# w_proj made ternary during batch 29 and w_fc during batch 31 of an attention kernel, and their turning moved into the start of the last stage

### What is the reference?

```python
# x is (32, 64, 256), ctx is (32, 1601, 256); 16 heads of 16; hidden width 1024, rank 16
x = x + cross_attention(layernorm(x), ctx, ctx, W_Q, b_Q, W_K, b_K, W_V, b_V, W_O, b_O)
x = x + rwkv_block(layernorm(x), ...)             # token mix with a scan, then channel mix
x = x + ffn(layernorm(x), fast_b, w_fc, w_proj, u, v, gate)

def _bitlinear(x, w_latent):
    scale = clip(mean(abs(w_latent), axis=1, keepdims=True), 1e-05, None)
    tern = clip(round(w_latent / scale), -1.0, 1.0)
    w = w_latent + (tern - w_latent)
    return x @ (w * scale).T

def ffn(x, fast_b, w_fc, w_proj, u, v, gate):     # w_fc is (1024, 256), w_proj (256, 1024)
    h = _bitlinear(x, w_fc) + gate * (x @ v.T @ fast_b.T @ u.T)
    r = maximum(h, 0.0)
    return _bitlinear(r * r, w_proj)
```

### What does the change do?

The diff moves the load of w_proj ahead of the key rows of batch 30, and that of w_fc ahead of the key rows of batch 31. The ternary work is cut into ten parts a matrix, of a reduction, a scale, and two parts for each quarter of 512 columns. Those of w_proj are placed between the key uses of VectorE in the step of batch 29; those of w_fc stand in the last step behind the low-rank product, which TensorE does at tile 3 instead of tile 6. The eight turns of weights and ScalarE's eight copies of them stand in `entry` and `first` of the tail. The natural weights live in `split0`, the room of the even batches' split context and later of `hid` of stream 1, and in the last third of `ctx_w`.

```diff
...
+PREPARED = {(NB - 3, 0): [(1, 0)], (NB - 3, 1): [(1, 1), (1, 2)], (NB - 3, 2): [(1, 3)], (NB - 3, 4): [(1, 4)],
+            (NB - 3, 5): [(1, 5)], (NB - 3, 6): [(1, 6)], (NB - 3, 8): [(1, 7)], (NB - 3, 9): [(1, 8)],
+            (NB - 3, 10): [(1, 9)]}
...
         wfp = ctx_w[:, NC * HID:2 * NC * HID].rearrange("p (h d) -> p h d", h=NHC)
+        split0 = sb("split0", [P, NC * KPAD])
+        hid1 = split0[:, 0:NHC * GTOK].rearrange("p (h k) -> p h k", h=NHC)
+        third = 2 * NC * HID
+        natural = [split0[:, 0:NHC * D].rearrange("p (r n) -> p r n", n=D),
+                   ctx_w[:, third:third + NC * HID].rearrange("p (r n) -> p r n", n=HID)]
+        low = split0[0:16, NHC * D:NHC * D + HID + 17]
+        low_v = ctx_w[0:16, third + NC * HID:third + NC * HID + D]
+        prep = natural, low[:, 0:HID], low_v, low[:, HID:HID + 16], low[:, HID + 16:HID + 17]
         with ExitStack() as st2:
...
-            sem(n) for n in ("low_in", "terned", "w_turned", "w_kept", "low_ps", "low_kept"))
+        low_in, terned, low_ps, low_kept = (sem(n) for n in ("low_in", "terned", "low_ps", "low_kept"))
...
-        words = KS[0][:, :, :].rearrange("p a k -> p (a k)")[:, 0:2 * 2 * NHC * D].bitcast(F32)
-        nat = [ctx_w[:, 2 * NC * HID:2 * NC * HID + NHC * D].rearrange("p (r n) -> p r n", n=D),
-               words[:, 0:NHC * D].rearrange("p (r n) -> p r n", n=HID)]
-        tern = [words[:, NHC * D:2 * NHC * D].rearrange("p (r n) -> p r n", n=n) for r, n in shapes]
-        mean, scale, inv = ([room[:, 11, 16 * j + NHC * m:16 * j + NHC * m + r] for m, (r, n) in enumerate(shapes)]
-                            for j in range(3))
-        low_u = room[0:16, 0:4, :].rearrange("p a d -> p (a d)")
-        low_v = room[0:16, 4, :]
-        mix = room[0:16, 5:9, :].rearrange("p a d -> p (a d)")
-        fast = room[0:16, 9, 0:16]
-        gate = room[0:16, 10, 0:1]
+        nat, low_u, low_v, fast, gate = prep
+        spare = wfp[:, :, :].rearrange("p h d -> p (h d)")
+        tern = [spare[:, 512 * i:512 * i + 512] for i in range(2)]
+        mean, scale, inv = ([spare[:, 1024 + 16 * j + NHC * m:1024 + 16 * j + NHC * m + r]
+                             for m, (r, n) in enumerate(shapes)] for j in range(3))
         maxed = sem("maxed")
         scored, exped, pv_done, ones_set = sem("scored"), sem("exped"), sem("pv_done"), sem("ones_set")
...
                 load_rows(fixed(2))
-                for n in range(3, NB):
-                    if n + 2 < NB:
-                        load_ctx(fixed(n + 2))
+                for n in range(3, NB - 2):
+                    load_ctx(fixed(n + 2))
                     load_rows(fixed(n))
                 sp.wait_ge(ctx_split, NB * NG)
-                sp.dma_start(nat[0], w["w_fc"].rearrange("(r p) n -> p r n", p=P)).then_inc(nat_in[0], 16)
-                sp.wait_ge(scored, (NB - 1) * 2 * KT)
                 sp.dma_start(nat[1], w["w_proj"].rearrange("(r p) n -> p r n", p=P)).then_inc(nat_in[1], 16)
-                sp.wait_ge(pv_done, (NB - 1) * KT)
-                for dst, name in ((low_u, "u_T"), (low_v, "v"), (fast, "fast_b"), (gate, "gate")):
-                    sp.dma_start(dst, w[name]).then_inc(low_in, 16)
+                sp.dma_start(low_v, w["v"]).then_inc(low_in, 16)
                 sp.dma_start(wo[:], w["w_o"].rearrange("(c p) n -> p c n", p=P)).then_inc(first_in, 16)
                 sp.dma_start(cols[:], w["cols"]).then_inc(first_in, 16)
+                load_rows(fixed(NB - 2))
+                sp.wait_ge(in_ring["V"], (NB - 1) * COUNT["V"])
+                sp.dma_start(nat[0], w["w_fc"].rearrange("(r p) n -> p r n", p=P)).then_inc(nat_in[0], 16)
+                for dst, name in ((low_u, "u_T"), (fast, "fast_b"), (gate, "gate")):
+                    sp.dma_start(dst, w[name]).then_inc(low_in, 16)
+                load_rows(fixed(NB - 1))
                 sp.wait_ge(first_in, 32)
...
                 step(fixed(NB - 2), fixed(NB - 1), None)
                 step(fixed(NB - 1), None, None)
-                act.wait_ge(ctx_split, NB * NG)
-                for b in range(4):
-                    k, i = b // 2, b % 2
-                    act.wait_ge(turned, b + 1)
-                    act.copy(wfc[:, k, 512 * i:512 * i + 512], ring[b][:, :]).then_inc(kept, 1)
-                for b in range(4):
-                    act.wait_ge(turned, 4 + b + 1)
-                    act.copy(wfp[:, 2 * b:2 * b + 2, :],
-                             ring[b][:, :].rearrange("p (h d) -> p h d", h=2)).then_inc(kept, 1)
             @block.vector
             def _(dve):
...
-                def ternary():
-                    dve.wait_ge(pv_done, (NB - 1) * KT)
-                    done = 0
-                    for m, (r, n) in enumerate(shapes):
+                def ternary_part(m, part):
+                    r, n = shapes[m]
+                    before = 0 if m == 1 else 23
+                    if part == 0:
                         dve.wait_ge(nat_in[m], 16)
                         dve.tensor_reduce(mean[m], nat[m], AX.X, ALU.add, apply_absolute_value=True).then_inc(terned, 1)
-                        dve.wait_ge(terned, done + 1)
+                        return
+                    if part == 1:
+                        dve.wait_ge(terned, before + 1)
                         dve.tensor_scalar(scale[m], mean[m], 1.0 / n, 1e-5, ALU.mult, ALU.max).then_inc(terned, 1)
-                        dve.wait_ge(terned, done + 2)
+                        dve.wait_ge(terned, before + 2)
                         dve.reciprocal(inv[m], scale[m]).then_inc(terned, 1)
-                        dve.wait_ge(terned, done + 3)
-                        if m == 0:
-                            dve.wait_ge(scored, (NB - 1) * 2 * KT)
-                        for i in range(r):
-                            dve.tensor_scalar(tern[m][:, i, :], nat[m][:, i, :], inv[m][:, i:i + 1], -1.0,
-                                              ALU.mult, ALU.max).then_inc(terned, 1)
-                        dve.wait_ge(terned, done + 3 + r)
-                        dve.tensor_scalar(tern[m], tern[m], 1.0, MAGIC, ALU.min, ALU.add).then_inc(terned, 1)
-                        dve.wait_ge(terned, done + 4 + r)
-                        dve.scalar_tensor_tensor(tern[m], tern[m], MAGIC, nat[m], ALU.subtract,
-                                                 ALU.subtract).then_inc(terned, 1)
-                        dve.wait_ge(terned, done + 5 + r)
-                        dve.tensor_tensor(tern[m], tern[m], nat[m], ALU.add).then_inc(terned, 1)
-                        dve.wait_ge(terned, done + 6 + r)
-                        for i in range(r):
-                            dve.tensor_scalar(nat[m][:, i, :], tern[m][:, i, :], scale[m][:, i:i + 1], None,
-                                              ALU.mult).then_inc(terned, 1)
-                        done += 6 + 2 * r
+                        return
+                    q, late = divmod(part - 2, 2)
+                    own = min(n, 512)
+                    rows_here = [(q * 512 // n + i, q * 512 % n) for i in range(512 // own)]
+                    k = len(rows_here)
+                    done = before + 3 + q * (3 + 2 * k)
+                    w_all = nat[m].rearrange("p r n -> p (r n)")[:, 512 * q:512 * q + 512]
+                    u = tern[q % 2]
+                    if not late:
                         dve.wait_ge(terned, done)
-                        if m == 0:
-                            low_rank()
+                        for i, (row, at) in enumerate(rows_here):
+                            dve.tensor_scalar(u[:, own * i:own * i + own], nat[m][:, row, at:at + own],
+                                              inv[m][:, row:row + 1], -1.0, ALU.mult, ALU.max).then_inc(terned, 1)
+                        dve.wait_ge(terned, done + k)
+                        dve.tensor_scalar(u, u, 1.0, MAGIC, ALU.min, ALU.add).then_inc(terned, 1)
+                        return
+                    dve.wait_ge(terned, done + k + 1)
+                    dve.scalar_tensor_tensor(u, u, MAGIC, w_all, ALU.subtract, ALU.subtract).then_inc(terned, 1)
+                    dve.wait_ge(terned, done + k + 2)
+                    dve.tensor_tensor(u, u, w_all, ALU.add).then_inc(terned, 1)
+                    dve.wait_ge(terned, done + k + 3)
+                    for i, (row, at) in enumerate(rows_here):
+                        dve.tensor_scalar(nat[m][:, row, at:at + own], u[:, own * i:own * i + own],
+                                          scale[m][:, row:row + 1], None, ALU.mult).then_inc(terned, 1)
                 def low_rank():
                     dve.wait_ge(low_in, 16 * 4)
                     for i in range(2):
                         dve.wait_ge(low_ps, i + 1)
-                        dve.tensor_scalar(mix[:, 512 * i:512 * i + 512], ring[i][0:16, :], gate, None,
+                        dve.tensor_scalar(low_u[:, 512 * i:512 * i + 512], ring[i][0:16, :], gate, None,
```

(118 more changed lines are left out.)

### What did one profiled run look like?

One profiled execution on the slowest core, in us unless ns is written; L12 is line 12 of the kernel. 1 busy time (PEld: TensorE's weight loads), 2 busy tenths in 40 slices (PEclk: granted clock), 3 DMA queues, 4 the chain that ended last, 5 costly groups with the idle time before them and its releaser, 6 DMA issues. The chain is left out here.

```text
span 1640.8 us, 54137 instructions
## 1 busy us (share of the span) xinstructions
PE 1545.2 (94%) x23612; PEld 1146.0 (70%) x23612; DVE 1047.4 (64%) x2140; ACT 964.9 (59%) x1713; POOL 282.1 (17%) x229
## 2 busy tenths in 40 slices
PE   5989999999999999999999999999997489999997
PEld 3557777776767777777776777777775378888886
DVE  5476666666666666666666666666667656666651
ACT  3456666666666666666666666666653345545442
POOL 4441111122211111112221111111100101111100
PEclk9989999999999999999999999999998789999998
DMA  6434444444444444444544444444331200000000
GB/s 204 141 112 120 117 115 120 113 109 141 108 105 105 118 117 115 118 112 112 137 113 105 105 115 116 116 118 118 70 88 37 77 1 7 7 7 7 7 7 13
DMA packets 84251, 150.70 MB, mean 92 GB/s; under 512 B 41744, under 2 KB 50208, under 8 KB 84016
## 3 DMA queue, kind: packets, MB, share of 16 engines
q1 hardware_dynamic: 82896, 146.65, 33.8%
q10 hardware_dynamic: 1120, 0.59, 0.1%
HBM read 64.29 MB, written 4.19 MB: 42 GB/s over the span
## 5 line engine op out<-in xcount | busy, mean ns | idle before, releaser
L782 DVE TENSOR_REDUCE mx<-ring 128x1 f32<-128x512 f32 x768 | 487.3, 683 | 229.8 <-PE ring L928 229.4
L735 ACT ACTIVATE PR<-sc 128x512 f32<-128x512 f32 (+1 forms) x832 | 451.1, 598 | 96.6 <-PE sc L956 92.5
L672 POOL TENSOR_TENSOR cTl<-ctx_w,cTh 128x1024 f16<-128x1024 f32 x120 | 198.8, 1656 | 872.5 <-ACT cTh L698 861.1
L956 PEld LDWEIGHTS sc<-QS,KS 128*128 128x128 f16 (+1 forms) x3328 | 217.7, 99 | 60.8 <-issue 2.3
L956 PE MATMUL sc<-QS,KS 128*128 128x128 f16 (+1 forms) x3328 | 256.1, 220 | 1.8 <-ACT PR L735 0.9
L972 PE MATMUL out_ps<-PR,V 128*32 128x64 f32 x13312 | 252.6, 222 | 4.6 <-issue 1.8
L193 DVE SCALAR_TENSOR_TENSOR Kl<-ring,bk_c,Kh 128x512 f16<-128x512 f32 x240 | 152.1, 634 | 159.5 <-ACT Kh L188 159.5
L928 PE MATMUL ring<-KS,QS 96*128 96x512 f16 x768 | 251.3, 383 | 2.7 <-DVE mx L782 2.7
L972 PEld LDWEIGHTS out_ps<-PR,V 128*32 128x32 f32 x13312 | 205.9, 110 | 64.9 <-ACT PR L735 34.6
L200 ACT COPY V<-ring 128x512 f32<-128x512 f32 (+1 forms) x217 | 120.4, 555 | 192.3 <-PE ring L181 192.3
L188 ACT ACTIVATE Kh<-ring,bk_c 128x512 f16<-128x512 f32 x240 | 143.0, 596 | 149.0 <-PE ring L166 143.7
(11 more groups left out here) (186 smaller groups left out, 1681.2 us busy)
## 6 DMA issues: line engine op xcount, KB each, us to landing
ctx_w<-in_ctx_T SPq DMA_DIRECT2D x32, 1601.0 KB, 7.6
KS<-Kh SPq DMA_DIRECT2D x512, 100.1 KB, 2.2
KS<-Kl SPq DMA_DIRECT2D x256, 100.1 KB, 2.2
QS<-q_rows SPq DMA_DIRECT2D x192, 16.0 KB, 1.9
xN<-in_x SPq DMA_DIRECT2D x4, 512.0 KB, 10.6
out_dram<-res SPq DMA_DIRECT2D x8, 256.0 KB, 2.1
q_rows<-qh SPq DMA_DIRECT2D x2, 512.0 KB, 2.6
q_rows<-ql SPq DMA_DIRECT2D x2, 512.0 KB, 3.1
```

Of the source, the lines that this page charges most:

```text
L672: pool.tensor_tensor(cTl[n % 2][:, :, w], ctxT[n % 2][:, :, w], cTh[n % 2][:, :, w], ALU.subtract).then_inc(ctx_split, 1)
L735: act.activation(PR[p_buf(b, t)][0:m, 512 * (j % 2):512 * (j % 2) + 512], sc[j % SC][0:m, :], ACT.Exp).then_inc(exped, 1)
L782: dve.tensor_reduce(mx[:, p, g:g + 1], bank[:, :], AX.X, ALU.max).then_inc(out_ring["B"], 1)
L956: last = pe.matmul(sc[j % SC][0:r, P * i:P * i + P], KS[b.par][:, p, P * t:P * t + r], QS[b.n % 3][:, p, :], start=True, stop=True)
```

### How long did it take before?

| | |
|---|---|
| time, median of 3 runs | 1640.05 us (1639.58 to 1641.42) |
| the profiled execution: time, span | 1642.6 us, 1640.8 us |
| busy over the span: TensorE, VectorE, ScalarE, GpSimd | 94%, 64%, 59%, 17% |
| mean granted TensorE clock | 0.98 |
| last step's first score matmul, last product's consumer on VectorE | 1237.72 us, 1274.52 us |
| first matmul of the tail | 1278.77 us |

### What was expected?

Bounds: TensorE in batch 29's step, VectorE's ternary work in the last step, one dependence chain in the fill. 16.5 us gained, less 2 in batch 29 and 3.5 in the fill, gives 11 us: 1629 us, range 1625 to 1634.5.

### What happened to the run time?

New time over old: 0.9959, so close to no change.

The changed kernel takes 1634.01 us, median of 9 runs (1632.89 to 1637.26), beside 1641.42 us (1639.18 to 1645.18) for 9 runs of the kernel before. The ratio is 0.9959, 95% interval 0.9946 to 0.9971: 6.7 us faster (1641.42 x 0.0041), between 4.8 and 8.9. The profiled execution after took 1633.72 us, its span is 1631.9 us, 8.9 us under the 1640.8 of before. Of the 2.2 us between the two figures 1.5 come from which executions were profiled: the one of the kernel before took 1642.6 us, 1.2 above its median, the one after 0.3 under its own.

A forecast was written before the change was run, and what follows sets the result against it.

The forecast's parts named there:

- batch 29's step: Step of batch 29: w_proj's added work nearly fills VectorE, ring banks come free late now and then, 2 us lost.
- the end of the last step: Last attention step: TensorE's last products and VectorE's w_fc both end at 1258 us, the select comes about 16.5 us earlier.
- two paths: Last step without turning and w_proj: TensorE's tiles with low-rank product, and VectorE's low-rank and w_fc, each ending near 1258 us.
- the fill: Start of the tail: turns and copies lose time on the dependence chain, a better clock returns some; together 3.5 us lost.
- waits behind turns 0 to 3: Fill, gaps ahead of first transposes and keys: four turns of some 2.2 us each exceed the gaps by 1.5 us.
- copies 4 and 5 ahead of the exponential: Fill: turns and copies 4 and 5 stand between the values and ScalarE's first exponential, 2 us lost.
- copies 6 and 7: Fill: these copies stand ahead of the tanh, 1 us lost.
- the keys' better clock: Fill: a busier TensorE may keep its clock for the keys and give 1 us back.
- the rival by which they lie end to end on the chain: Fill: eight turns and copies end to end cost another 10 us; with batch 29 VectorE-bound, 1645.5 us; chance of slower 0.03.

### Why was the prediction too high in size, and what it had right?

Predicted was 1629.0 us, 11 us faster, range 1625 to 1634.5. Measured was 6.7 us faster by the ratio (0.9959, 0.9946 to 0.9971), 8.9 us in the one pair of traces; the median of 1634.01 us lies at the upper edge of the range. Two of its terms fell short: batch 29's step by 2.0 to 3.7 us, the end of the last step by 1.3.

**The main cause.** The last attention step fell from 36.7 to 21.4 us, by 15.2, because both its engines were relieved at once: TensorE of turning the weights, for which it had waited 6.6 us, and VectorE of w_proj. Neither half alone brings anything. With the turns moved but w_proj still done in the last step the kernel took 1642.3 us, ratio 1.0003 (0.9994 to 1.0012), and that step 35.9 us. With w_proj early but the turns in their old place it took 1649.5 us, ratio 1.0048 (1.0031 to 1.0065), and that step 38.8 us; most of the 7.9 us lost there is batch 29's step, 42.7 instead of 37.0 us. The prediction read this rightly: two paths, both to be shortened.

**Failed step: batch 29, predicted 2 us.** The prediction set w_proj's work against VectorE's idle time in that step, 12 us against 13, and put the loss at 2 us. It was 4.0 us in the changed kernel's trace (37.0 to 41.0) and 5.6 to 5.7 in the traces of three variants with the same step (42.7). With that work left out, its load in place, the step is 37.0 us again and the kernel's ratio 0.9929 (0.9914 to 0.9943), 4.9 us under the changed kernel. So it is VectorE's work and not the loads, and this term was undersized two to three times. The reckoning missed three things. The 12 us were those of uncut work; cut into quarters and run back to back, w_proj takes 14.4 us. Idle time can be filled only where TensorE does not need the next maximum, so TensorE waited 3.2 us for ring banks where it had waited 0.2. And in three of five traces of this step TensorE's granted clock then fell to 0.50 to 0.67 for some 3 us, worth 1.7 us. The Trainium skill, "TensorE: Matmul & The Clock Gate", Part 1, describes a gate with two levels, 1.2 and 2.4 GHz, set by how busy the array was of late. The rows agree in that the fall stands right behind the waits, where TensorE was busy 1.3 to 1.7 of 3 us, and that none of the three traces of this step without these waits shows it. They do not show what decides it: the two traces in which the clock stayed up have the same waits and 1.34 us of work in 3 us at the same place.

**Failed step: the end of the last step.** The prediction let TensorE's last products and VectorE's low-rank product and w_fc end at the same time, 1258 us on the clock of the kernel before, w_fc "cut into quarters, with more waits", and gave 16.5 us. It was 15.2: on that clock VectorE ended at 1259.3, TensorE at about 1256. Low-rank product and w_fc take 16.8 us on VectorE (1246.48 to 1263.29) where they took 14.6. With w_fc uncut in the changed kernel, the last step is 19.0 instead of 21.4 us, so the cut costs 2.4 us, and as VectorE is the last to end here (with w_fc's work left out the step is 18.4 us) all of it counts. Most of the added cost is not in waits but in a fixed part of each operation: 0.693 us for 512 columns, 2.29 for 2048, so four of the one are 0.48 us more than one of the other, and three of the operations are cut this way. The Trainium skill, "VectorE: DVE Perf Modes", section "The TRN2 errata — SBUF-src ops pay a fixed extra latency per instruction", says that one large tile pays the extra latency once and many small ones pay it each time, and gives (N+151)/0.96 ns for an fp32 add, 691 and 2291 ns; the traces agree, with 692 and 2293.

**Right in sum, not in parts: the fill, predicted 3.5 us.** The fill is the start of the tail, where the turns now stand; the prediction let the gaps there take four turns and copies delay ScalarE. From the first projection to the turn back, where TensorE turns the token mix's result back, it lost 3.3 us: waits behind turns 0 to 3 1.4 (predicted 1.5), copies 4 and 5 ahead of the exponential 1.6 (2), copies 6 and 7 0.3 (1), the keys' better clock -1.9 (-1), and 1.8 that was not foreseen: the 16 projections took 6.42 us where they had taken 3.69, at a granted clock of 0.57 instead of 1.00. That the parts come out near 3.5 in sum is luck. In all six traces with w_proj's turns gone from just ahead of the projections these took 5.07 to 6.42 us, behind waits of 1.05 to 18.49 us; in the two with the turns there they took 3.69. With all turns and copies left out of the fill the kernel was 2.5 us under the changed one (ratio 0.9944, 0.9926 to 0.9962), so the rival by which they lie end to end on the chain, 10 us, falls. From the last select to the end the changed kernel lost 2.3 us and not 3.3, as 0.4 us were gained ahead of the first projection and 0.6 behind the turn back.

**Missed: batch 30's step, 1.0 us to the good.** It fell from 31.4 to 30.4 us in each kernel with the loads moved, with or without w_proj's work. Before, TensorE stood 1.01 us for no reason the profile shows, 0.5 us after the 1 MB load of w_proj was issued, and no longer does. That the load's traffic held something up that TensorE needed is a guess, and no kernel moved the loads alone: all seven share the new places of loads and buffers.

**The sum,** by the traces: -15.2 last step, -1.0 batch 30, +4.0 batch 29, +2.3 from the last select on, +1.1 in the first 1169 us, where the edits do nothing: -8.9 but for rounding. In an execution in which the clock falls in batch 29's step 1.7 us less is gained. How often it does in the timed executions is not known, as only one of each kernel was profiled. The timed gain of 6.7 us is smaller also because the profiled execution of the kernel before was 1.2 us slower than its median.

### What carries over to other kernels?

When two engines each hold up the same stretch, relieve both or neither: either half of this change alone gave nothing or made it slower. Work moved into another engine's idle time is only free if that engine is not the one that frees the busy engine's buffers; count the idle time between the moments at which a buffer must come free, not over the step, and price the work as it will be cut. Cutting work into parts pays a fixed cost for each operation, so cut where the parts must fit between others and leave whole what runs alone on its engine at the end of a stretch.

### What did the runs show of the hardware that was not expected?

- TensorE's clock fell in three of five executions of the same step behind waits of 1.15, 0.21 and 0.30 us close together, and stayed up in two with the same waits; the fall made that step 42.7 instead of 41.0 us.
- Turns put into TensorE's idle gaps partly pay for themselves: keys and values behind them took 5.34 us at a granted clock of 1.00 (6.26 in the slowest trace), and 7.60 at 0.71 in the kernel before, behind gaps.
- TensorE waited 1.01 us without a releaser right after a 1 MB load had been issued. Shorter waits of this kind, of 0.2 to 0.3 us, stand elsewhere in some traces.
